# A token mixer and a mixture of experts: the conv output's four masked groups are added on VectorE before one transpose, and the experts' rows are gathered over more beats

### What does this kernel compute?

```python
def conv(x, ...):                       # on _ln_c(x)
    r = jnp.einsum('bhwc,cd->bhwd', x, w_reduce)
    r = jax.nn.relu((r - mean) * (gamma / jnp.sqrt(var + BN_EPS)) + beta)
    kgen = jnp.einsum('bhwd,de->bhwe', r, w_span) + b_span
    kgen = kgen.reshape(B, H, W, G, K * K)
    ...
    out = jnp.einsum('bhwgk,bhwkgc->bhwgc', kgen, patches)
    return out.reshape(B, H, W, C)

def ffn(x, ...):                        # on _ln_t(t)
    logits = xf @ gate_w + gate_b
    probs = jax.nn.softmax(logits, axis=-1)
    top2_vals, top2_idx = jax.lax.top_k(probs, 2)
    cw = jnp.zeros((N, Ee)).at[jnp.arange(N)[:, None], top2_idx].add(top2_vals)
    ...
        h = jax.nn.gelu(xf @ w1 + bb1, approximate=False)
        y = h @ w2 + bb2
        acc = acc + we[:, None] * y

x = x + conv(_ln_c(x), ...)
t = t + ffn(_ln_t(t), ...)
```

### What does the change do?

VectorE reduces the four masked groups of a strip to one tile `strip_sum` of 128 x 112, one beat after it masked them, and TensorE transposes that one tile where it transposed four and accumulated. The gathers of a block go over beats 43 to 74, that is into the first beats of the next block (the last ones over 43 to 62 as before), and `mix` follows six beats behind them. Since rows are then in use for longer, there are four buffers of `t_row`, three of `pos` and `wt`; the store of a block moves from beat 3 to beat 17, and the copies of expert weights have three buffers where they had four, so `stage` runs two tiles ahead instead of three.

```diff
-    GATHER = (43, 63)
+    GATHER = (43, 75)
-    MIX_LAG = 4
+    MIX_LAG = 6
+    def gathered_at(beat):
+
+        made = []
+        for back in (3, 2):
+            n = beat // BEATS - back
+            if 0 <= n < LAST:
+                span = GATHER if n < LAST - 1 else (GATHER[0], BEATS - 1)
+                made += [(n, i) for i in rows_moved(beat - BEATS * (n + 2), span)]
+        return made
...
-        t_row = [sb(f"t_row{i}", [T, COLS * C]) for i in range(3)]
+        t_row = [sb(f"t_row{i}", [T, COLS * C]) for i in range(4)]
+        strip_sum = sb("strip_sum", [128, T])
...
-        w1_now = [sb(f"w1_now{i}", [128, HID]) for i in range(4)]
+        w1_now = [sb(f"w1_now{i}", [128, HID]) for i in range(3)]
...
-                if o == 3 and 0 <= n - 3 < NC:
+                if o == 17 and 0 <= n - 3 < NC:
                     store_out(n - 3)
...
-                if 0 <= n - 2 < LAST:
-                    for i in rows_moved(o, GATHER):
-                        gather(n - 2, i)
+                for m, i in gathered_at(beat):
+                    gather(m, i)
...
             def take_conv(t):
                 dve.wait_ge(main_done, t + 1)
-                if t >= 2:
-                    dve.wait_ge(back_done, t - 1)
...
+            def sum_groups(t):
+
+                dve.wait_ge(conv_ready, t + 1)
+                if t >= 1:
+                    dve.wait_ge(back_done, t)
+                dve.tensor_reduce(strip_sum[:, :], conv[t % 2][:, :].rearrange("p (g k) -> p k g", g=4),
+                                  AX.X, ALU.add).then_inc(strip_summed, 1)
...
             def expert_visit(n, i):
                 if i:
                     put_y(n, i - 1)
-                    if i + 3 < NT:
-                        stage(n, i + 3)
-                if i >= SLOTS - 4 and n + 1 < LAST:
-                    stage(n + 1, i - SLOTS + 4)
+                    if i + 2 < NT:
+                        stage(n, i + 2)
+                if i >= SLOTS - 3 and n + 1 < LAST:
+                    stage(n + 1, i - SLOTS + 3)
...
                 if live and j in (0, 2, 4, 6):
                     take_conv(4 * Q + j // 2)
+                if live and j in (1, 3, 5, 7):
+                    sum_groups(4 * Q + j // 2)
                 if j and visit(beat):
                     expert_visit(*visit(beat))
...
-                m, at = divmod(beat - MIX_LAG, BEATS)
-                if 0 <= m - 2 < LAST - 1:
-                    for i in rows_moved(at, GATHER):
-                        mix(m - 2, i)
+                for m, i in gathered_at(beat - MIX_LAG):
+                    if m < LAST - 1:
+                        mix(m, i)
...
             def turn_back(t):
                 Q, s = divmod(t, STRIPS)
-                pe.wait_ge(conv_ready, t + 1)
+                pe.wait_ge(strip_summed, t + 1)
...
-                for x_ in range(4):
-                    mm = pe.matmul(back[0:T, s * 128:(s + 1) * 128], conv[t % 2][:, x_ * T:(x_ + 1) * T], ident[:, :],
-                                   is_transpose=True, start=(x_ == 0), stop=(x_ == 3), skip_group_check=True)
-                mm.then_inc(back_done, 1)
+                pe.transpose(back[0:T, s * 128:(s + 1) * 128], strip_sum[:, :], ident[:, :]).then_inc(back_done, 1)
```

More of the change, by code:

```diff
@@ L203, in metaformer_kernel @@
         pos_f = sb("pos_f", [T, 2 * COLS])
-        pos = [sb(f"pos{i}", [T, 2 * COLS], U32) for i in range(2)]
-        wt = [sb(f"wt{i}", [T, 2 * COLS]) for i in range(2)]
+        pos = [sb(f"pos{i}", [T, 2 * COLS], U32) for i in range(3)]
+        wt = [sb(f"wt{i}", [T, 2 * COLS]) for i in range(3)]
         ge = sb("ge", [1, NT * E])
@@ L240, in metaformer_kernel @@
         win_loaded = [sem(f"win_loaded{i}") for i in range(WSLOTS)]
-        t_loaded = [sem(f"t_loaded{i}") for i in range(3)]
-        out_stored = [sem(f"out_stored{i}") for i in range(3)]
+        t_loaded = [sem(f"t_loaded{i}") for i in range(4)]
+        out_stored = [sem(f"out_stored{i}") for i in range(4)]
         xin_loaded = [sem(f"xin_loaded{i}") for i in range(2)]
@@ L266, in metaformer_kernel @@
         conv_ready = sem("conv_ready")
+        strip_summed = sem("strip_summed")
         back_done = sem("back_done")
@@ L329, in w1_at @@
         def w1_at(n, i):
-            return w1_now[(NT * n + i) % 4]
+            return w1_now[(NT * n + i) % 3]
         def load_expert_of(eng, engine, n, i):
@@ L465, in load_t @@
             def load_t(n):
-                if n >= 3:
-                    sp.wait_ge(out_stored[n % 3], 16 * 8 * (n // 3))
+                if n >= 4:
+                    sp.wait_ge(out_stored[n % 4], 16 * 8 * (n // 4))
                 if n == 2:
@@ L474, in load_t @@
                     for s in range(STRIPS):
-                        sp.dma_start(cols(t_row[n % 3], 4 * s, 4)[a * W:(a + 1) * W],
+                        sp.dma_start(cols(t_row[n % 4], 4 * s, 4)[a * W:(a + 1) * W],
                                      x[:, 8 * n + 2 * s + a, :, :].rearrange("b w c -> w b c")) \
-                            .then_inc(t_loaded[n % 3], 16)
+                            .then_inc(t_loaded[n % 4], 16)
             def store_strip(n, s):
@@ L481, in store_strip @@
                     sp.dma_start(out[:, 8 * n + 2 * s + a, :, :].rearrange("b w c -> w b c"),
-                                 cols(t_row[n % 3], 4 * s, 4)[a * W:(a + 1) * W]).then_inc(out_stored[n % 3], 16)
+                                 cols(t_row[n % 4], 4 * s, 4)[a * W:(a + 1) * W]).then_inc(out_stored[n % 4], 16)
             def store_out(n):
@@ L608, in _ @@
                 store_strip(LAST, g)
-            for i in range(3):
-                sp.wait_ge(out_stored[i], 16 * 8 * len(range(i, NC, 3)))
+            for i in range(4):
+                sp.wait_ge(out_stored[i], 16 * 8 * len(range(i, NC, 4)))
         @block.gpsimd
@@ L665, in scatter @@
                 k, c = divmod(i, COLS)
-                pool.indirect_dma_start(xrows[n % 2], bass.IndirectOffsetOnAxis(ap=pos[n % 2][:, i:i + 1], axis=0),
+                pool.indirect_dma_start(xrows[n % 2], bass.IndirectOffsetOnAxis(ap=pos[n % 3][:, i:i + 1], axis=0),
                                         tn[:, c * C:(c + 1) * C], None) \
@@ L686, in gather @@
                 pool.indirect_dma_start(got[:, slot * C:(slot + 1) * C], None, yrows[n % 2],
-                                        bass.IndirectOffsetOnAxis(ap=pos[n % 2][:, k * COLS + c:k * COLS + c + 1], axis=0)) \
+                                        bass.IndirectOffsetOnAxis(ap=pos[n % 3][:, k * COLS + c:k * COLS + c + 1], axis=0)) \
                     .then_inc(got_row[slot], 16)
@@ L926, in moments2 @@
                     dve.wait_ge(rstd1_ready, 4)
-                moments(cols(t_row[n % 3], 8 * hf, 8), st2, both2, diff2, nm2, vi2, sq2, ve2, LN2_EPS, v, ln2_step,
+                moments(cols(t_row[n % 4], 8 * hf, 8), st2, both2, diff2, nm2, vi2, sq2, ve2, LN2_EPS, v, ln2_step,
                         ve2_ready, parts)
@@ L940, in apply2 @@
                     c = 8 * hf + k
-                    ins = dve.tensor_scalar(tn[:, c * C:(c + 1) * C], t_row[n % 3][:, c * C:(c + 1) * C],
+                    ins = dve.tensor_scalar(tn[:, c * C:(c + 1) * C], t_row[n % 4][:, c * C:(c + 1) * C],
                                             rs2[:, k:k + 1], nb2[:, k:k + 1], ALU.mult, ALU.add)
@@ L977, in add_back @@
                 if q == 0 and hf == 0:
-                    dve.wait_ge(t_loaded[n % 3], 16 * 8 * (n // 3 + 1))
-                to = cols(t_row[n % 3], 8 * hf, 8)[:, :, 32 * q:32 * q + 32]
+                    dve.wait_ge(t_loaded[n % 4], 16 * 8 * (n // 4 + 1))
+                to = cols(t_row[n % 4], 8 * hf, 8)[:, :, 32 * q:32 * q + 32]
                 nc.vector.tensor_tensor(to, to, back[0:T, hf * 256:hf * 256 + 256].rearrange("p (k c) -> p k c", c=32),
@@ L1050, in second_chosen @@
                 nc.vector.tensor_tensor(by_col(oh[1]), by_col(sc), spread(r0), ALU.is_equal).then_inc(soft_step, 1)
-                nc.vector.tensor_tensor(wt[n % 2][:, 0:COLS], m0[:, :], rec[:, :], ALU.mult).then_inc(soft_step, 1)
-                nc.vector.tensor_tensor(wt[n % 2][:, COLS:2 * COLS], m1[:, :], rec[:, :], ALU.mult) \
+                nc.vector.tensor_tensor(wt[n % 3][:, 0:COLS], m0[:, :], rec[:, :], ALU.mult).then_inc(soft_step, 1)
+                nc.vector.tensor_tensor(wt[n % 3][:, COLS:2 * COLS], m1[:, :], rec[:, :], ALU.mult) \
                     .then_inc(soft_step, 1)
@@ L1060, in all_gates @@
                     nc.vector.tensor_tensor(by_col(tile), by_col(oh[k]),
-                                            wt[n % 2][:, k * COLS:(k + 1) * COLS].unsqueeze(2).to_broadcast([T, COLS, E]),
+                                            wt[n % 3][:, k * COLS:(k + 1) * COLS].unsqueeze(2).to_broadcast([T, COLS, E]),
                                             ALU.mult).then_inc(soft_step, 1)
@@ L1081, in dense_add @@
                     c = 4 * g + k
```

(20 more changed lines are left out.)

### What does the profiler show before the change?

One profiled execution on the slowest core, in us unless ns is written; L12 is line 12 of the kernel. 1 busy time (PEld: TensorE's weight loads), 2 busy tenths in 40 slices (PEclk: granted clock), 3 DMA queues, 4 the chain that ended last, 5 costly groups with the idle time before them and its releaser, 6 DMA issues.

```text
span 1019.4 us, 31136 instructions
## 1 busy us (share of the span) xinstructions
PE 897.7 (88%) x11582; PEld 794.1 (78%) x11582; DVE 510.5 (50%) x1829; ACT 487.9 (48%) x978; POOL 425.6 (42%) x473
## 2 busy tenths in 40 slices
PE   1788849888999997999889996999979996799998
PEld 0567648778889986889888996988978996587777
DVE  6412244434564575545764556643656337434355
ACT  3444412355566643665446654565535552454331
POOL 4000010570127573475725667074662757200451
PEclk9578775799999998999889998999979998799999
DMA  7557875255728483775828667484735632310112
GB/s 161 122 131 161 288 170 100 78 158 146 159 67 233 119 191 88 176 206 144 184 70 203 178 163 160 110 210 113 163 100 127 172 103 69 86 41 21 42 47 66
DMA packets 172851, 135.87 MB, mean 133 GB/s; under 512 B 63830, under 2 KB 159350, under 8 KB 172256
## 3 DMA queue, kind: packets, MB, share of 16 engines
q1 hardware_dynamic: 158930, 110.46, 44.1%
q0 software_dynamic: 12288, 22.04, 8.2%
q10 hardware_dynamic: 1486, 1.38, 0.6%
HBM read 85.59 MB, written 48.23 MB: 131 GB/s over the span
## 4 chain that ended last, share of the span: by engine, by line
PE 52%; DVE 7%; issue 5%; POOL 4%; DMA 3%; ACT 1%; DVEq 1%; ACTq 0%; POOLq 0%
PE kg L1398 11%; PE kg L1362 9%; PE hy L1470 7%; PE hy L1480 7%; PE kg L1528 6%; PE kg L1513 5%; DMA got<-yrows,pos 3%; PE kg L1410 3%; POOL got L686 2%; PE hy L1461 2%; DVE tn L941 1%; PE misc L1433 1%; PE misc L1423 1%; PE misc L1341 1%; DVE st L893 1%
## 5 line engine op out<-in xcount | busy, mean ns | idle before, releaser
L768 ACT ACTIVATE kb<-kg 112x896 f32<-112x896 f32 x220 | 201.6, 917 | 175.4 <-PE kg L1362 173.8
L666 POOL DMA_INDIRECT xrows<-tn,pos x192 | 183.3, 955 | 212.0 <-issue 112.5
L1362 PE MATMUL kg<-rT,wk 98*112 98x112 f32 x1760 | 246.8, 304 | 18.0 <-DVE t_row L980 7.6
L686 POOL DMA_INDIRECT got<-yrows,pos x192 | 183.2, 954 | 186.4 <-issue 126.3
L1362 PEld LDWEIGHTS kg<-rT,wk 98*112 98x112 f32 x1760 | 212.6, 194 | 40.2 <-issue 28.2
L1398 PE MATMUL kg<-kb,win 112*32 112x64 f32 x6272 | 199.7, 290 | 8.6 <-ACT kb L768 6.4
L806 ACT ACTIVATE hT<-hy,table 128x128 f32<-128x128 f32 x420 | 131.2, 366 | 149.1 <-PE hy L1470 143.7
L1398 PEld LDWEIGHTS kg<-kb,win 112*32 112x32 f32 x6272 | 169.1, 127 | 28.9 <-issue 19.0
L961 DVE TENSOR_TENSOR conv<-kg,group_mask 128x448 f32<-128x448 f32 x112 | 69.7, 622 | 141.1 <-PE kg L1398 140.3
L1470 PE MATMUL hy<-xT,w_now 128*128 128x128 f32 x840 | 139.6, 291 | 0.0
L1175 DVE TENSOR_TENSOR yo<-hy,table 128x128 f32<-128x128 f32 x210 | 60.6, 288 | 155.7 <-PE hy L1480 151.6
(11 more groups left out here) (141 smaller groups left out, 809.9 us busy)
## 6 DMA issues: line engine op xcount, KB each, us to landing
win<-xpad SPq DMA_DIRECT2D x56, 784.0 KB
xin<-xrows SPq DMA_DIRECT2D x48, 256.0 KB
yrows<-yo SPq DMA_DIRECT2D x48, 256.0 KB
t_row<-in_x_dram SPq DMA_DIRECT2D x64, 112.0 KB
xpad<-xs SPq DMA_DIRECT2D x240, 28.0 KB
out_dram<-t_row SPq DMA_DIRECT2D x56, 112.0 KB
xs<-in_x_dram SPq DMA_DIRECT2D x48, 112.0 KB
xrows<-tn SPq DMA_DIRECT2D x4, 896.0 KB, 13.5
```

What stands on the lines that cost most here:

```text
L666: pool.indirect_dma_start(xrows[n % 2], bass.IndirectOffsetOnAxis(ap=pos[n % 2][:, i:i + 1], axis=0), tn[:, c * C:(c + 1) * C], None) \
L686: pool.indirect_dma_start(got[:, slot * C:(slot + 1) * C], None, yrows[n % 2], bass.IndirectOffsetOnAxis(ap=pos[n % 2][:, k * COLS + c:k * ...
L768: act.activation(kb[:, lo:lo + 8 * PATCHES].rearrange("p (h k) -> p h k", h=2), kg_set[set_of(Q, p)][0:WIN, :].rearrange("p (h k) -> p h k ...
L1362: mm = pe.matmul(to[0:WIN, i * PATCHES:(i + 1) * PATCHES], wk[:, at:at + WIN], r[:, :, :, b4 + i], start=True, stop=True, skip_group_check ...
```

### How long did it take before?

| | before |
|---|---|
| median of 3 runs | 1024.13 us (1023.45 to 1025.41) |
| the profiled execution's own time | 1021.24 us |
| its span in the profile | 1019.4 us |
| TensorE matmul (PE) busy | 897.7 us (88%), 11582 matmuls |
| VectorE (DVE) busy | 510.5 us (50%) |
| ScalarE (ACT) busy | 487.9 us (48%) |
| GpSimd (POOL) busy | 425.6 us (42%) |
| mean granted TensorE clock | 0.913 of full speed |

### What happened to the run time?

New time over old: 1.094, so slower.

| | before | after |
|---|---|---|
| median of four | 1024.77 us (1023.45 to 1032.78) | 1125.9 us (1116.71 to 1142.7) |
| ratio after to before | | 1.094, 95% interval 1.081 to 1.107 |
| PE busy (profiled execution, as in the rows below) | 897.7 us | 934.7 us, with 336 matmuls fewer |
| VectorE busy | 510.5 us | 602.5 us |
| mean granted TensorE clock | 0.913 | 0.838 |

The change made the kernel 9.4% slower. The profiled execution of the changed kernel was the longest of its four (1142.7 us; the others had granted clocks of 0.868 to 0.882 and took 1116.7 to 1133.0 us), so the sizes in its rows lie at the upper end, and the ratio leaves it out.

What follows compares the result with a forecast made beforehand. TensorE was taken to bound the kernel where the change acts. Waits less saved transposes (+49 us) and wider gathers (-25 us) gave +24 us, with 6 us absorbed elsewhere: 1042 us, between 1008 and 1066.

Steps and rivals of the forecast that it cites:

- The saved transposes: TensorE's turning back: three of four transposes go, saving about 0.3 us a strip, some 34 us over 112 strips.
- The sum lands behind the bias and the weight copy: VectorE's list after an expert visit: TensorE waits 1.0 us, resumes 0.7 us later in some 63 strips, about +40 us.
- Ten microseconds more for softmax steps and mixing: VectorE's list: softmax steps or mixing listed before the sum lengthen TensorE's wait, +10 us.
- the 63 us: TensorE's waits of 1.0 us for the sum in some 63 strips with visits, before the saved 0.3 us is taken off.
- Nothing was charged for the granted clock: At blocks' ends, clock entered only as a gain: wider gathers give back 25 us for wait and clock together.
- Twenty-five microseconds back from wider gathers: Blocks' ends: spread gathers shorten TensorE's 29.6 us wait for normalised tokens and lift the clock, -25 us together.
- Six microseconds of slip absorbed elsewhere: No place named: some of the +24 us slip is absorbed elsewhere in the kernel, put at 6 us.
- waits less saved transposes: TensorE at the turning back: +40, +10, -6 for quarters' first strips, +5 for quarters without visits, together +49 us.

### Why was the prediction wrong: the wait foreseen, the block ends and the clock not?

The main cause of the loss (9.4%; by the medians 101 us, 1024.8 to 1125.9 us) is that TensorE waits for the sum, because the call that makes it stands one beat behind the mask in VectorE's in-order list, after the expert visit's bias and weight copy, the mixing and the normalisation. With that one call moved right behind the mask, and the same operations on every engine, the kernel took 1021.4 us. With the sum left where it was but not waited for, and the four transposes back, it took 1025.6 us. With the sum and the single transpose put alone into the kernel before it took 1138.2 us.

The prediction said 1042 us, some 17 us slower, between 1008 and 1066. The direction and the wait it named were right; it counted a sixth of the loss. Its steps:

- The saved transposes: 0.3 us a strip, some 34 us in all. Right in size, with some luck: it was read from the loads of the four weights (0.42 us), while the four matmuls held TensorE 71.8 / 112 = 0.64 us. The transposes of all strips (the turning back) kept TensorE busy for 71.8 us before, for 40.5 us after the change and for 35.6 us with one transpose and the sum behind the mask.
- The sum lands behind the bias and the weight copy, and TensorE waits 1.0 us in each strip with a visit. Right in mechanism and near in size: outside the block ends, over strips with and without visits and without one wait of 13.6 us that the kernel before has too, 69 waits averaged 0.98 us. The sum itself was priced from the mask at 0.62 us (and would have ended at 554.82 by the rows used, not 554.86) and took 0.91 us, but that price matters little: with two additions in 0.66 us at the same place the wait was 115.3 us where it had been 128.6 us, and the kernel still took 1113.5 us.
- Ten microseconds more for softmax steps and mixing listed ahead of the sum. Outside the block ends the 69 waits came to 67.8 us, no more than the 63 us and these ten together. The larger item was not in the sum: in the last two strips of each block, a normalisation pass over eight columns stands between the mask and the sum (1.64 us of statistics in the one, 2.13 us of application in the other). Those 14 strips waited 2.3 to 4.5 us each, 47.2 us together. The program's list showed it: the mask of a strip at beat 52, behind it at the same beat the statistics, and the sum at beat 53.
- Nothing was charged for the granted clock; it was entered only as a gain of the wider gathers. This is the step that failed outright, and the largest term that was missing. With the waits the mean granted clock went from 0.913 to 0.838 in the profiled execution (0.868 to 0.882 in the other three), and three groups of matmuls that were not touched held TensorE longer (before, then after; busy us, mean ns, idle before):

```profile
L1362 PE MATMUL kg<-rT,wk 98*112 98x112 f32 x1760 | 246.8, 304 | 18.0 <-DVE t_row L980 7.6
L1470 PE MATMUL hy<-xT,w_now 128*128 128x128 f32 x840 | 139.6, 291 | 0.0
L1480 PE MATMUL hy<-table,hT 128*128 x840 | 134.6, 284 | 0.6 <-ACT xT L796 0.3
```

```profile
L1380 PE MATMUL kg<-rT,wk 98*112 98x112 f32 x1760 | 264.1, 315 | 17.9 <-DVE t_row L997 9.0
L1485 PE MATMUL hy<-xT,w_now 128*128 128x128 f32 x840 | 154.0, 313 | 3.8 <-DVE yo L1192 3.2
L1495 PE MATMUL hy<-table,hT 128*128 x840 | 146.5, 303 | 1.3 <-ACT xT L807 0.4
```

  That is 43.6 us more for the same instructions. It is not a matter of the longest execution alone: with the two additions in place of the reduction, in an execution of 1103.8 us at a clock of 0.871, the three took 257.0, 148.4 and 139.9 us, 24.3 us more than before. The strips' own 6272 small matmuls did not lengthen (199.7 us before, 200.1 us after). TensorE's matmuls were busy 37.0 us longer in all (897.7 to 934.7 us), although the turning back had fallen from 71.8 to 40.5 us; so all others together took 68.3 us more, where the prediction had nothing.
- Twenty-five microseconds back from wider gathers, for wait and clock together. It was less: without the sum, the rest of the change gave 17 us (1008.9 against 1026.2 us), and TensorE's wait for the normalised tokens went from 29.6 to 18.5 us. With the sum in place, the medians differ by 12 us (1125.9 against 1138.2 us), but the two sets of executions overlap, so a gain there is not shown.
- Six microseconds of slip absorbed elsewhere. No run isolates it; VectorE's added work, with its result waited for by nobody, cost 17 us (1025.6 against 1008.9 us).

The span of the profiled executions closes on these terms: 1140.8 - 1019.4 = 121.4 us. TensorE's wait at the turning back grew by 128.6 - 18.8 = 109.8 us, its busy time by 37.0 us, and the wait for the normalised tokens fell by 20.5 us; that makes 126.3 us, and 5 us of shorter waits elsewhere are the rest. Set against the prediction: waits less saved transposes were counted at 49 us and came to 109.8 - 31.3 = 78.5 us, of which the block ends hold 47.2 us; the longer matmuls were counted at nothing and came to 68.3 us.

The clock and the waits go together over all runs, which is not the same as one shown to cause the other: with 115 to 134 us of waits at the turning back the profiled clocks were 0.830, 0.838 and 0.871; with 36 us it was 0.914, and with 15 to 19 us 0.907, 0.913 and 0.922. What bears on the direction is the order in time at one block's end: the four matmuls of an expert's second product took 0.61 us before a wait of 1.64 us and 1.06 us behind it; they were back at 0.67 us some 3.5 us after the next wait, of 3.07 us, and at 1.06 us again behind the third, of 3.31 us. The stretch from 420 to 440 us, behind that third wait, was granted 0.50. The Trainium skill ("TensorE: Matmul & The Clock Gate", Part 1) says that the array's ordinary state is the throttled 1.2 GHz and that activity releases it; this case's trace agrees with the first half, with the slow products and those 0.50 right behind the waits, while the release came late: the same products still took 1.06 us at 456 us. How much of the loss each of the two, waits and clock, would be by itself was not separated.

The version with four transposes stays the fastest: the wider gathers without any sum took 1008.9 us, 12.5 us less than with the sum at the better of the two places tried. Three transposes saved are worth less here than 0.9 us of VectorE in every strip costs.

### What carries over to other kernels?

When a step is put between two engines, go through the consumer's wait on the in-order list of the producing engine: everything that is listed between the step that makes its inputs and the new step can become part of the wait, and it has to be counted for each kind of strip or block end, with the rare long items (a normalisation pass here) first. Put such a step right behind the one that feeds it; here that move alone brought 1125.9 us back to 1021.4 us. And where the engine that waits is the one that sets the time, price its waits with the clock it may lose: three groups of matmuls that nobody touched became 7 to 10% longer here in an execution of 1142.7 us, and 4 to 6% in one of 1103.8 us.

### What did the runs show of the hardware?

A reduction over strided elements cost more here than one over neighbours. Both of these are of the kernel before and reduce 112 x 128 to 112 x 16 (minimum, median and maximum ns); the first reads neighbours, the second strides over its tile:

```profile
L1017 DVE TENSOR_REDUCE m<-ex x7: 277/286/289, 174.7 to 879.8; 112x16 f32<-112x128 f32 x7
```

```profile
L1142 DVE TENSOR_REDUCE pos_f<-sc x12: 367/372/377, 184.1 to 781.6; 112x16 f32<-112x128 f32 x12
```

The first takes a maximum and the second adds, but that is not the difference: an addition over neighbours of the same shape took 277 ns. Between the two rows lie 86 ns for 128 elements; an estimate from it for 448 elements is 0.30 us, and 0.62 us (the mask's price) plus 0.30 us is 0.92 us, near the 0.91 us that the sum took. That the stride is the whole of the excess is not shown. The rows were there to be read before the prediction. The Trainium skill ("SBUF — State Buffer", in the section "Door 1: The DMA port swizzle") says that accesses which stay in one 16-byte line run at full bandwidth and that each step to another line is paid for; these two rows agree in direction.

TensorE's clock did not merely dip at the waits: in the changed kernel it stayed at the 1.2 GHz level for all of 420 to 440 us and most of 440 to 460 us (0.50 and 0.57), though its matmuls were busy for 17.5 and 18.8 of 20 us there. In the kernel before, at the end of the same block, a single wait of 6.84 us was also followed by slow products (1.06 us at 393.25 us), but they were back at 0.61 us at 398.96 us; the two 20 us stretches there were granted 0.83 and 1.00. Not every block's end of the changed kernel was that slow: 560 to 580 us and 700 to 720 us, two blocks' ends later on, were granted 0.75.
